# The last expert stage run pair by pair, the shared expert started after one routed batch, and projections of sparse attention in other places

## The edit

In the last stage the three blocks become one. Two pairs of batches are routed and dispatched ahead of the slot tiles, and pair p from 2 on in fifteen small pieces, one per slot tile, from tile 0 for pair 2 and from tile 16(p - 3) + 12 for the others. GpSimd's part of the norms stands between its scatters, gate and up are one matmul of 256 columns, ScalarE instead of VectorE copies the outputs, and eight instead of four buffers take gathered rows. The zeroing of the slots' array in DRAM moves to the start of sparse attention. In the shared expert's stage TensorE waits for two loads instead of five, one batch instead of two is routed ahead of the units, and the sort starts two units later. In sparse attention projections and norms take other places.

```diff
-    SORT = 7 * NI
+    SORT = 7 * NI + 2
     SCALE = SORT + 13
     XR = 8
 
     def routes(i):
 
-        return [b for b in (2 * i + 2, 2 * i + 3) if b < B]
-
-    x_order = [("R", 0), ("R", 1), ("F", 0)]
+        return [b for b in (2 * i + 1, 2 * i + 2) if b < B]
+
+    x_order = [("R", 0), ("F", 0)]
...
+            for dst, src in ((ident[:, :], "ident"), (wr[:, :, :], "gate_w")):
+                sp.dma_start(dst, A[src]).then_inc(first_in, 16)
+            for dst, src in ((wg, "sh_gate"), (wu, "sh_up"), (wd, "sh_down")):
+                sp.dma_start(dst[:, :, :], A[src]).then_inc(loaded, 16)
...
+            pe.wait_ge(first_in, 32)
+            turn("R", 0, 0)
+            turn("R", 0, 1)
+            turn("F", 0, 0)
+            logits(0)
+            turn("F", 0, 1)
             pe.wait_ge(loaded, LOADED)
-            for b in range(2):
-                for c in range(2):
-                    turn("R", b, c)
-                logits(b)
-            for c in range(2):
-                turn("F", 0, c)
             for u in range(UNITS):
...
+            for b in range(2):
                 norm.stats(nc, dve, H, b)
                 apply(b)
-            for b in range(2):
-                largest(b)
             for u in range(UNITS):
                 i, c = u // NI, u % NI
                 gated(u)
                 if c == 0 and i:
                     add(i - 1)
-                    if routes(i - 1):
-                        largest(2 * i + 1)
-                if c == 2 and routes(i):
-                    largest(2 * i + 2)
-                coming = 2 * i + 3 + c // 2
...
-    MIDDLE = {0: ("Q1",), 1: ("X0", "X1"), 2: ("KV1",), 3: ("KV3",)}
-    LATE = {0: (), 1: ("KV0",), 2: ("KV2",), 3: ("Q0",)}
+    MIDDLE = {0: ("Q1",), 1: ("KV0",), 2: ("KV2",), 3: ()}
+    LATE = {0: ("X0", "X1"), 1: ("KV1",), 2: ("KV3",), 3: ("Q0",)}
     TURN_AT = ROUNDS
     RANK_AT = ROUNDS + 1
 
     def coming(G, table):
 
-        b = G // NG + (2 if G % NG else 1)
-        return [(key, b) for key in table[G % NG]] if b < B else []
+        b = G // NG + 2
+        events = [(key, b - (key == "Q1")) for key in table[G % NG]]
+        return [(key, c) for key, c in events if c < B]
...
+            sp.wait_ge(set_, 3)
+            v = S["slots_x"].rearrange("(g p r) d -> g p r d", p=P, r=8)
+            for g in range(SLOT_ROWS // (8 * P)):
+                sp.dma_start(v[g], zeros[:, :].unsqueeze(1).to_broadcast([P, 8, D])).then_inc(zeroed, 16)
+            sp.wait_ge(zeroed, 16 * (SLOT_ROWS // (8 * P)))
...
-                ahead = G // NG + 2
+                ahead = 2 if G == 0 else G // NG + 3
+                norm_now = (G == 0 or G % NG == 3) and ahead < B
...
-                for key, b in coming(G, MIDDLE):
+                for key, b in coming(G, LATE):
...
 def top2_experts(nc, A, S, H, out):
-
-
-    with ExitStack() as outer:
-        m = Bufs(nc, outer, "t2")
-        read_slot = m.sb("read_slot", [P, 2, TILES], I32)
-        weight = m.sb("weight", [P, 2, TILES])
-        write_slot = m.sb("write_slot", [P, 2, TILES], I32)
-        xs = m.sb("xs", [P, TILES, D])
-        with ExitStack() as both:
-            m = Bufs(nc, both, "t2n")
-            lgs = m.sb("lgs", [P, TILES, E2])
-            router_logits(nc, A, S, H, xs, lgs)
-            dispatch(nc, A, lgs, read_slot, write_slot, weight)
-        slot_experts(nc, A, S, H, xs, read_slot, write_slot, weight, out)
...
+    N, PAIRS, PT, XT, GR = SLOT_ROWS // P, B // 2, 2 * TPB, 8, 8
...
+    def first_step(p):
+
+        return 0 if p == 2 else (p - 3) * E2 + 12
...
+        def pair_at(n, k):
+
+            for p in range(2, PAIRS):
+                if first_step(p) + k == n:
+                    return p
+            return None
+
+        def summed_tile(n):
+
+            j, u = n // E2 - 1, n % E2 - ADD_AT
+            return j * PT + u if j >= 0 and 0 <= u < PT else None
...
+            def load(n):
+                if n % E2 == 0:
+                    sp.wait_ge(scattered, 32 * PT * (n // E2 + 1))
+                if n >= XT:
+                    sp.wait_ge(x_turned, n - XT + 1)
+                sp.dma_start(xt[:, n % XT, :], xv[n]).then_inc(x_in[n % XT], 16)
...
+        @block.gpsimd
+        def _(pool):
+            def scatter(p, a, z):
+                if a == 0:
+                    pool.wait_ge(slots_ready, p + 1)
+                    if p:
+                        pool.wait_ge(scattered, 32 * PT * p)
+                for u in range(a, z):
+                    t = p * PT + u
                     for c in range(2):
+                        nc.gpsimd.indirect_dma_start(S["slots_x"][0:(p + 1) * PAIR_ROWS, :], bass.IndirectOffsetOnAxis(ap=write_slot[:, c, t:t + 1], axis=0),
+                                                     xs[:, p % 3, u, :], None, bounds_check=(p + 1) * PAIR_ROWS - 1, oob_is_err=False).then_inc(scattered, 16)
+
+            def gather(p):
                 for k in range(4):
+                    pool.wait_ge(o_out[k], 64 * (p + 1))
+                for t in range(p * PT, (p + 1) * PT):
+                    if t >= GR:
+                        pool.wait_ge(summed, 2 * (t - GR + 1))
                     for c in range(2):
+                        nc.gpsimd.indirect_dma_start(got_rows[:, t % GR, c, :], None, S["slots_y"][0:(p + 1) * PAIR_ROWS, :],
+                                                     bass.IndirectOffsetOnAxis(ap=read_slot[:, c, t:t + 1], axis=0)).then_inc(got[t % GR], 16)
+
+            nc.gpsimd.memset(flag[:, :, :, :], 1.0).then_inc(flag_set, 1)
+            pool.wait_ge(flag_set, 1)
+            nc.gpsimd.memset(flag[:, :, :, 0:1], 0.0).then_inc(flag_set, 1)
+            pool.wait_ge(norm.set, 2)
+            norm.power(nc, pool, 0)
+            norm.power(nc, pool, 1)
+            scatter(0, 0, 3)
+            norm.power(nc, pool, 2)
+            scatter(0, 3, 6)
+            norm.power(nc, pool, 3)
+            scatter(0, 6, PT)
+            scatter(1, 0, 4)
+            norm.power(nc, pool, 4)
+            scatter(1, 4, 6)
+            norm.power(nc, pool, 5)
+            scatter(1, 6, PT)
+            norm.power(nc, pool, 6)
+            scatter(2, 0, 3)
+            norm.power(nc, pool, 7)
+            scatter(2, 3, PT)
+            for j in range(1, PAIRS):
+                gather(j - 1)
+                p = j + 2
+                if p < PAIRS:
+                    scatter(p, 0, 3)
+                    if p + 1 < PAIRS:
+                        norm.power(nc, pool, 2 * p + 2)
+                    scatter(p, 3, 5)
+                    if p + 1 < PAIRS:
+                        norm.power(nc, pool, 2 * p + 3)
+                    scatter(p, 5, PT)
+            gather(PAIRS - 1)
...
+            def gate_up(n):
+                e = n % E2
+                if n < E2 and e % 4 == 0:
+                    pe.wait_ge(w_in[e // 4], 32)
+                pe.wait_ge(xT_ready, n + 1)
+                if n >= 2:
+                    pe.wait_ge(hs_ready, n - 1)
+                for c in range(2):
+                    mm = nc.tensor.matmul(pG[n % 2][:, 0:2 * I2], xT[:, n % 2, c, :], wgu[:, e, c, :], start=c == 0, stop=c == 1)
+                mm.then_inc(gu_full, 1)
...
+            pe.wait_ge(loaded, 32)
+            for p in range(2):
+                for b in (2 * p, 2 * p + 1):
+                    for c in range(2):
+                        turn_row(b, c)
+                    logits(b)
+                count(p)
+            turn(0)
+            turn(1)
+            gate_up(0)
+            for n in range(N):
+                if n + 2 < N:
+                    turn(n + 2)
+                turn_h(n)
+                if n + 1 < N:
+                    gate_up(n + 1)
+                down(n)
+                for k, half, c in ((1, 0, 0), (2, 0, 1), (3, 1, 0), (4, 1, 1)):
+                    p = pair_at(n, k)
+                    if p is not None:
+                        if half and c == 0:
+                            logits(2 * p)
+                        turn_row(2 * p + half, c)
+                p = pair_at(n, 5)
+                if p is not None:
+                    logits(2 * p + 1)
+                p = pair_at(n, 10)
+                if p is not None:
+                    count(p)
...
+            def copy_o(n):
+                act.wait_ge(down_full, n + 1)
+                if n >= 4:
+                    act.wait_ge(o_out[n % 4], 16 * (n // 4))
+                nc.scalar.activation(o[:, n % 4, :], pD[n % 2][:, 0:D], ACT.Copy).then_inc(o_ready, 1)
...
+            def apply(b):
+                p = b // 2
+                if p >= 3:
+                    dve.wait_ge(scattered, 32 * PT * (p - 2))
+                norm.apply(nc, dve, H, b, lambda t: xs[:, p % 3, b % 2 * TPB + t, :], xn_ready)
...
+            def ahead(p, k):
+
+                if k == 0:
+                    stats(2 * p)
+                elif k == 1:
+                    apply(2 * p)
+                elif k == 2:
+                    stats(2 * p + 1)
```

(241 more changed lines are left out.)

252 lines of the change are left out of this document (131 added, 121 removed).

## The program it belongs to

```python
h = tok(x)                               # embedding + short-time Fourier feature
h = h + diff_attention(layernorm(h))     # differential attention
h = h + top1_ffn(layernorm(h))           # 32 experts, one per token, and a shared expert
h = h + sparse_attention(layernorm(h))   # keeps the best 40% of the keys of each head
h = h + top2_ffn(layernorm(h))           # 16 experts, two per token

# top2_ffn
gate_probs = softmax(x @ w_router)                   # [16, 512, 16]
top_k_probs, ei = top_k(gate_probs, 2)
flat = ei.swapaxes(0, 1).ravel()
pos = cumsum(one_hot(flat)) - 1                      # place within the expert, per batch
buf[ei, pos] = x                                     # capacity 64 rows per expert and batch, more are dropped
o = (silu(buf @ w_gate) * (buf @ w_fc)) @ w_proj     # per expert
y = sum(top_k_probs * o[ei, pos])
```

## The kernel as it stood

| what | value |
|---|---|
| median of 3 runs | 3770.68 us (3769.74 to 3774.16) |
| the profiled execution, its own time | 3770.43 us |
| its span in the profile | 3768.9 us |
| TensorE busy | 3249.4 us, 86% |
| VectorE busy | 1918.6 us, 51% |
| ScalarE busy | 1378.0 us, 37% |
| GpSimd busy | 1096.2 us, 29% |
| shared expert's stage begins | about 1114 us |
| last expert stage: router, dispatch, slots | from 3265, 3355 and 3408 us |

### One profiled run, no edit

One profiled execution on the slowest core, in us unless ns is written; L12 is line 12 of the kernel. 1 busy time (PEld: TensorE's weight loads), 2 busy tenths in 40 slices (PEclk: granted clock), 3 DMA queues, 4 the chain that ended last, 5 costly groups with the idle time before them and its releaser, 6 DMA issues. The chain is left out here.

```text
span 3768.9 us, 61714 instructions
## 1 busy us (share of the span) xinstructions
PE 3249.4 (86%) x21892; PEld 1897.1 (50%) x21893; DVE 1918.6 (51%) x3767; ACT 1378.0 (37%) x2079; POOL 1096.2 (29%) x1097
## 2 busy tenths in 40 slices
PE   7858999999979999798999865899999998765885
PEld 6524454554436656455666522444444444464664
DVE  2136777767644543111111166688877776463444
ACT  2224555555522214122222251344444444322332
POOL 0057777877510006000000080000000000015775
PEclk9978999999979999899999987799999998657998
DMA  0000000000012003435331120000000000315665
GB/s 18 27 0 1 1 1 1 1 1 1 1 56 98 1 1 139 171 106 170 112 113 45 45 86 23 1 1 1 1 1 1 1 1 1 130 52 180 204 200 174
DMA packets 125163, 204.56 MB, mean 54 GB/s; under 512 B 21015, under 2 KB 101238, under 8 KB 118249
## 3 DMA queue, kind: packets, MB, share of 16 engines
q1 hardware_dynamic: 73705, 114.43, 8.9%
q0 software_dynamic: 23040, 56.40, 4.9%
q10 hardware_dynamic: 28224, 30.95, 2.5%
HBM read 119.60 MB, written 92.84 MB: 56 GB/s over the span
## 5 line engine op out<-in xcount | busy, mean ns | idle before, releaser
L482 ACT ACTIVATE dif_prob<-dif_score 128x2048 f32<-128x2048 f32 (+1 forms) x192 | 306.2, 1595 | 309.2 <-PE dif_score L554 309.2
L442 POOL TENSOR_TENSOR dif_rr<-dif_ss,dif_rms_half_neg 128x16 f32<-128x16 f32 x128 | 386.3, 3018 | 10.0
L1880 ACT ACTIVATE ma_prob<-ma_score 102x2048 f32<-102x2048 f32 x128 | 240.5, 1879 | 359.8 <-PE ma_score L1593 359.8
L363 DVE RECIPROCAL dif_rden<-dif_den 128x512 f32<-128x512 f32 x64 | 214.7, 3355 | 206.9 <-PE dif_den L568 206.8
L722 DVE TENSOR_TENSOR ro_hs<-ro_gs,ro_pU 128x512 f32<-128x512 f32 x96 | 66.0, 688 | 449.3 <-ACT ro_gs L692 449.3
L1732 DVE TENSOR_REDUCE ma_qtok<-ma_score 128x8 f32<-128x1632 f32 x128 | 238.0, 1859 | 89.7 <-PE ma_score L1584 89.6
L450 POOL TENSOR_SCALAR_AFFINE_SELECT dif_prob<-dif_prob 128x512 f32<-128x512 f32 x256 | 183.1, 729 | 243.9 <-ACT dif_prob L482 243.8
L781 POOL TENSOR_TENSOR ma_var<-ma_mv,ma_eps 128x4 f32<-128x4 f32 x16 | 3.2, 199 | 805.7 <-DVE ma_mv L777 805.7
L568 PE MATMUL dif_o<-dif_prob,dif_v 128*32 128x512 f32 (+3 forms) x2048 | 196.3, 455 | 29.6 <-DVE dif_yh L365 21.7
L648 PE MATMUL ro_pG<-t_rows,ro_xT 128*128 x384 | 186.1, 608 | 25.8 <-DMA t_rows<-in_ro_gu_dram 25.8
L554 PE MATMUL dif_score<-dif_turned 16*128 16x512 f32 (+3 forms) x2048 | 196.1, 475 | 10.2 <-ACT dif_prob L482 8.0
(11 more groups left out here) (302 smaller groups left out, 6524.4 us busy)
## 6 DMA issues: line engine op xcount, KB each, us to landing
t_rows<-in_ro_gu_dram SPq DMA_DIRECT2D x32, 1024.0 KB, 5.3
t_rows<-in_ro_down_dram POOLq DMA_DIRECT2D x32, 512.0 KB
scratch_slots_x<-rl_zeros SPq DMA_DIRECT2D x16, 1024.0 KB
se_xt<-scratch_slots_x SPq DMA_DIRECT2D x128, 128.0 KB
scratch_slots_y<-se_o SPq DMA_DIRECT2D x128, 128.0 KB
scratch_sorted_x<-sh_zeros SPq DMA_DIRECT2D x12, 1024.0 KB
scratch_sorted_y<-t_rows ACTq DMA_DIRECT2D x96, 128.0 KB, 1.7
t_rows<-scratch_sorted_x ACTq DMA_DIRECT2D x92, 128.0 KB, 2.1
```

What stands on the lines that cost most here:

```text
L363: nc.vector.reciprocal(rden[:, :], den[:, :]).then_inc(rden_ready, 1)
L442: nc.gpsimd.tensor_tensor(rr[:, c], ss[:, c], half_neg[:, :], ALU.pow).then_inc(rms_ready, 1)
L482: nc.scalar.activation(prob[:, s, :, 0:WIDTH[s]], score[:, :, 0:WIDTH[s]], ACT.Exp, scale=HD ** 0.5).then_inc(exp_done, 1)
L1880: nc.scalar.activation(prob[0:HALF_KEEP, kc, :, :], score[0:HALF_KEEP, :, :], ACT.Exp, scale=HD ** -0.5).then_inc(exp_done, 1)
```

## Timing with the edit

The edit saved 1.6% of the run time.

The changed kernel takes 3708.69 us (median of 4 runs, 3703.11 to 3716.47) where the kernel before takes 3770.92 (4 runs, 3769.74 to 3774.16): a ratio of 0.9835, with a 95% interval of 0.9816 to 0.9854, or 62 us less. The profiled execution was the slowest of the four (3716.47 us, span 3714.9). Both profiles are cut at VectorE's first instruction of each stage, and the end of the shared expert's stage at the routed experts' first gated tile (VectorE `ro_hs`).

What follows compares the result with a forecast made beforehand. GpSimd's 256 indirect DMAs, 329 us, were taken to pace the last stage: 33 + 329 + 22 + 53 + 9 = 446 us against 503, -57. With -6 in the shared stage and -3 in sparse attention it predicted 3703 us, range 3672 to 3735.

Steps and rivals of the forecast that it cites:

- That GpSimd's indirect DMAs set the floor of the last stage, at 1.28 us each: Last stage: GpSimd's 256 indirect DMAs stay at the same price and set the pace, 329 us in all.
- 33 us from the start of the stage to the first scatter: Last stage: norm, turns, logits and a small dispatch for two batches precede the first scatter, about 33 us against 144.
- 53 us of mutual waits: Last stage: slot steps, dispatch and GpSimd hold each other up at stream start and before the last gather, 53 us.
- 446 us for the stage, so -57: Last stage: 33 + 329 + 22 (norms) + 53 + 9 (last add and store) = 446 us against 503.
- small terms: Last stage: sixteen norms on GpSimd, about 1.4 us each, 22 us; last add and store, 9 us.
- the same work, so -3: Sparse attention: the moved projections keep their work, so the stage takes only 3 us less.
- 10 us forward, less 3 for routing and some for the later sort, so -6: Shared expert's stage: first unit about 10 us sooner, 3 us of routing returns, sort two units later: 6 us less.
- The way to the other side: Last stage: dispatch misses the steps between norm and scatter, six pairs each hold GpSimd 12 us: 3776 us; slower given 0.04.
- The three terms: Predicted savings: last stage 57 us, shared expert's stage 6 us, sparse attention 3 us.

## Review

### Why the total was right and its parts were not

The forecast was 3703 us, 68 us less; 3708.7 came, 62 us less. The direction and the range held, but by steps that missed in opposite directions: the last stage was to bring 57 us and brought 19, sparse attention 3 and brought 31, the shared expert's stage 6 and brought 16. The forecasts and the gains both sum to 66 us. That the total fits is luck.

The main cause of the measured outcome is three separate gains, the largest of them in sparse attention, where TensorE no longer stands idle for 1.98 us once per batch and then runs at half speed. Stage by stage, over the profiles with and without each edit: sparse attention takes 983.6, 993.4 and 996.8 us with the old order and 955.4 to 967.7 with the new one (five profiles), about 31 us less; the last expert stage takes 502.8 to 504.0 us in its old form (three profiles) and 484.1 and 484.7 in the new one, 19 less (GpSimd's first scatter comes 100 us sooner, 42.8 us into the stage instead of 143, and the rest of the stage grows from 360 to 442 us); the shared expert's stage 443.9 to 445.7 us in its old form and 429.2 to 429.5 in the new one, 16 less. The kernel before with only one of these edits took 0.9907, 0.9934 and 0.9963 of its time; measured together, 0.9835.

- **That GpSimd's indirect DMAs set the floor of the last stage, at 1.28 us each.** Right as a price: after the change they still start 1.28 us apart. Wrong as the pace: a pair's 32 DMAs and two norms are 44 us, and the late scatters came 47.8 us apart. (256 DMAs at 1.28 us are 328 us, not 329.)
- **33 us from the start of the stage to the first scatter.** It was 42.8. The step overlooked that VectorE waits for three small constant loads before its first norm, and that 6 MB of weights are issued beside them; the wait was 11.9 us. With the weights issued later it was 3.5 us and the first scatter came at 34.5 us, so the 33 us of work were well sized and the load was the omission.
- **53 us of mutual waits.** This is the term that was mis-sized: GpSimd waited 89 us after its first scatter. 14 us are for the second pair's slots, 28 us stand ahead of the third pair's scatters (22 for the fourth pair's statistics, 6 for the third's slots), 16 us are for slots of the five pairs after them, and 30 us for results of the slot stream at the end. The prediction had such waits at the start and in front of the last gather, where they came to 73 us, and none in the middle. The cause of the middle ones is an order, not work: in VectorE's program the pieces of a pair's dispatch stand behind adds of gathered rows, which GpSimd gathers only after the scatter that the last dispatch fed. Moving GpSimd's norms earlier alone changed nothing (3712.6 us; scatters 48 us apart; VectorE's waits for gathered rows 15.2 us in two pairs instead of 1.4). Moving the adds four slot tiles later as well opened this ring: scatters 44 us apart, no wait ahead of them, the stage 455.9 us, the kernel 3677.5 us. The adds were not moved alone.
- **446 us for the stage, so -57.** It came to 484.7, so -18: 10 us from the load and 36 from the waits, less 7 from small terms (14 norms at 1.26 us after the first scatter are 18 us, not 22, and the tail from the last issue was shorter).
- **Sparse attention: the same work, so -3.** The step failed by arguing from the amount of work alone. In one group of each batch a projection stood ahead of the score matmuls that VectorE's maximum waits for, and nothing behind them. TensorE waited 1.98 us for the maximum and ran its next matmuls at half speed (1.90 us for the same eight that take 1.07). The new order puts matmuls behind the scores: the wait is 0.96 us, and the clock stays up. The norm in that group was not what held the maximum, since in the last batches of the changed kernel the wait of 1.98 us comes back with no norm there. Four groups took 54.6 us before and 52.3 to 52.8 after. In some batches of the old order the half speed lasted longer (a group of 17.6 or 19.2 us instead of 14.6); in the middle of the stage with the new order there is none of it. That is -16 us in the two profiles compared and -31 over all eight. What the other moved projections do by themselves stays open.
- **The shared stage: 10 us forward, less 3 for routing and some for the later sort, so -6.** The first unit came 12 us forward, and nothing was given back: the units' pace stayed 27 us for four, and the stretch where routing ends and the sort begins took 3 us less. It was -16.
- **The way to the other side, a dispatch that does not fit and costs 12 us a pair.** GpSimd did wait for a pair's slots, but 1 to 4 us a pair in the middle of the stream, 16 us in all, and not because the dispatch is too long: with the adds and norms in other places it fits.
- **The sum.** The three terms (57, 6 and 3) take 66 us from 3770.7, which gives 3704.7; the forecast had 3703.

Some 5 us of the difference of the two profiles lie ahead of the changed code, so a single pair of profiles does not split the total more finely than that.

### What to carry to other kernels

When stages are merged into one pipeline, write down for each in-order queue what stands behind what, and follow the rings that result: here moving GpSimd's norms earlier only moved the wait to VectorE's adds (3712.6 us), and moving the adds later as well removed it (3677.5 us). Moving equal work within a loop is not neutral: put it behind the instructions whose result the fullest engine will wait for, and not ahead of them. Issue small loads that the first instruction needs before large ones that are needed later, on every queue.

### What the runs showed of the hardware

In sparse attention TensorE was busy for 373 of 400 us. Its waits of 1.98 us were followed by half speed, mostly for about 4 us, after some waits for 7 or 10, and in two batches of one profile for about 20. The granted clock over the 400 us was 0.94 to 0.96 in the three profiles with these waits, and 0.99 to 1.00 in the five whose waits there were 0.96 us at most; so a wait of 2 us cost more than it lasted. VectorE waited 11.9 us for three small loads when 6 MB of weights were issued beside them on another queue, and 3.5 us when they were not. Indirect DMAs of 128 rows of 1 KB, issued back to back by GpSimd, started 1.28 us apart before and after the change.
